# Summing the five neighbours of the local attention on GpSimd or on VectorE

**Trace summary.** The page is one execution under the profiler, slowest core; times in us unless marked ns, Lnnn a source line. Parts: engine busy times, 40 slices in busy tenths (PEclk is TensorE's granted clock), DMA queues, the critical chain, the costliest instruction groups (busy, mean ns, idle before and its releaser), DMA issues.

```text
span 2025.7 us, 30133 instructions
## 1 busy us (share of the span) xinstructions
PE 1644.2 (81%) x8264; PEld 780.2 (39%) x8264; DVE 1331.4 (66%) x2698; ACT 1040.7 (51%) x1978; POOL 715.6 (35%) x1113
## 2 busy tenths in 40 slices
PE   5657979898899889898989898998889863388773
PEld 2412423533453344335334533443233222266552
DVE  3256889598769858895988598778769211155441
ACT  1311656477467646773766477566747642232221
POOL 3101210344224423532352344235524414355553
PEclk7766989899989989998999899999879686598995
DMA  4161250533233342404341433323241100132336
GB/s 163 62 113 40 102 112 1 141 112 63 45 131 107 47 105 102 104 26 112 114 95 29 125 120 55 55 104 111 44 110 58 34 6 0 54 52 58 63 48 178
DMA packets 125955, 162.02 MB, mean 80 GB/s; under 512 B 19116, under 2 KB 86449, under 8 KB 125798
## 3 DMA queue, kind: packets, MB, share of 16 engines
q1 hardware_dynamic: 109926, 148.61, 28.5%
q0 software_dynamic: 13568, 7.31, 2.7%
q10 hardware_dynamic: 2304, 4.20, 0.5%
HBM read 103.36 MB, written 58.52 MB: 80 GB/s over the span
## 4 chain that ended last, share of the span: by engine, by line
PE 48%; DVE 15%; DMA 9%; issue 8%; POOL 8%; SPq 6%; ACT 5%; DVEq 0%; POOLq 0%; ACTq 0%
PE bank L1270 10%; PE bank L1239 9%; PE bank L1258 8%; PE bank L1196 5%; DVE gmax L1703 5%; POOL t_d L1107 5%; PE bank L1117 3%; PE bank L1297 2%; ACT prob L1503 2%; SPq L896 2%; DMA parts_d<-parts 2%; PE bank L1307 2%; DMA ql_tok<-ql_d 2%; PE bank L1188 2%; DMA k_stack<-parts_d 1%
## 5 line engine op out<-in xcount | busy, mean ns | idle before, releaser
L1503 ACT ACTIVATE prob<-bank 128x512 f32<-128x512 f32 x1024 | 572.1, 595 | 318.0 <-PE bank L1258 315.8
L1703 DVE TENSOR_REDUCE gmax<-bank 128x1 f32<-128x512 f32 x1024 | 658.1, 681 | 82.3 <-PE bank L1239 80.2
L1239 PE MATMUL bank<-k_stack,q_stack 96*128 96x512 bf16 x1024 | 407.1, 401 | 67.5 <-DVE gmax L1703 34.6
L1258 PE MATMUL bank<-q_stack,k_stack 99*128 99x512 bf16 x1024 | 393.2, 399 | 44.3 <-ACT prob L1503 32.5
L1270 PE MATMUL bank<-prob,v_tok 128*32 128x512 f32 x2048 | 283.7, 627 | 0.0
L1239 PEld LDWEIGHTS bank<-k_stack,q_stack 96*128 96x128 bf16 x1024 | 101.6, 99 | 373.3 <-DVE gmax L1703 265.6
L1258 PEld LDWEIGHTS bank<-q_stack,k_stack 99*128 99x128 bf16 x1024 | 99.1, 99 | 221.2 <-ACT prob L1503 159.1
L1016 POOL TENSOR_TENSOR mv<-stats 128x4 f32<-128x4 f32 x64 | 13.0, 203 | 481.8 <-DVE stats L1675 481.8
L1051 POOL TENSOR_TENSOR lprod<-ql_tok,kv_win 128x640 f32<-128x640 f32 x64 | 101.6, 1608 | 219.8 <-DMA ql_tok<-ql_d 215.6
L1107 POOL DMA_INDIRECT t_d<-v_tok,token_e x80 | 132.0, 1650 | 106.5 <-DVE v_tok L1901 76.3
L1058 POOL TENSOR_TENSOR lprod<-ls,kv_win 128x640 f32<-128x640 f32 x64 | 85.6, 1358 | 237.0 <-DVE ls L1758 237.0
(11 more groups left out here) (210 smaller groups left out, 2450.4 us busy)
## 6 DMA issues: line engine op xcount, KB each, us to landing
kv_win<-kv_d SPq DMA_DIRECT2D x32, 1280.0 KB, 5.5
parts_d<-parts SPq DMA_DIRECT2D x16, 768.0 KB, 3.6
q_stack<-parts_d SPq DMA_DIRECT2D x96, 128.0 KB, 5.9
k_stack<-parts_d SPq DMA_DIRECT2D x96, 128.0 KB, 6.4
kv_d<-lqkv SPq DMA_DIRECT2D x64, 128.0 KB, 2.2
rows_d<-rows SPq DMA_DIRECT2D x10, 528.0 KB
cprob<-rows_d SPq DMA_DIRECT2D x8, 660.0 KB, 4.5
x_cm<-in_x_dram SPq DMA_DIRECT2D x8, 512.0 KB, 5.1
```

Source lines behind the costliest of these rows:

```text
L1239: mm(max_ps[max_bank(n)][:, :], q_stack[quad][0:KROWS, h, i * P:(i + 1) * P], k_stack[quad][0:KROWS, h, j * HN:(j + 1) * HN], start=True, ...
L1258: mm(score_ps[n % 2][:, :], k_stack[quad][0:KM, h, j * P:(j + 1) * P], q_stack[quad][0:KM, h, half * HN:(half + 1) * HN], start=True, stop ...
L1503: nc.scalar.activation(prob[:, g % 2, h, :], score_ps[n % 2][:, :], ACT.Exp).then_inc(exp_made, 1)
L1703: v.tensor_reduce(gmax[:, h, i, j:j + 1], max_ps[max_bank(n)][:, :], AX.X, ALU.max)\
```

**Old kernel.**

| what | value |
|---|---|
| median of three runs | 2027.45 us |
| the profiled execution, its own time | 2027.68 us |
| its span in the trace | 2025.7 us |
| mean granted TensorE clock | 0.877 |
| TensorE busy (matmuls) | 1644.2 us, 81% |
| VectorE (DVE) busy | 1331.4 us, 66% |
| ScalarE (ACT) busy | 1040.7 us, 51% |
| GpSimd (POOL) busy | 715.6 us, 35% |
| busy between 800 and 1000 us | TensorE 182.16, VectorE 162.77, ScalarE 128.35, GpSimd 74.25 us |

**Computes.**

```python
k_win = jnp.stack([kp[:, j:j + Sq] for j in range(WINDOW)], axis=2)
v_win = jnp.stack([vp[:, j:j + Sq] for j in range(WINDOW)], axis=2)
scores = jnp.einsum('bshd,bswhd->bshw', q, k_win) / np.sqrt(hd).astype(np.float32)
scores = jnp.where(valid[None, :, None, :], scores, -jnp.inf)
attn = jax.nn.softmax(scores, axis=-1)
o = jnp.einsum('bshw,bswhd->bshd', attn, v_win).reshape(Bq, Sq, D)
return o @ out_w.T + out_b
```

**Change tried.** The strided reduction of `lprod` over its five neighbours, one VectorE instruction for each pair of tiles, becomes three additions of contiguous rows on GpSimd: two pairs of neighbours at once, then their sum, then the fifth. A new semaphore orders them. The wait for the transposes of the picture before, ahead of the first write to `ol_tok`, moves to GpSimd as well, and the scheduler's entry for the step names the other engine and 2.7 us.

```diff
-    "local_out": [("dve", 2.3, 0.2)],
+    "local_out": [("pool", 2.7, 0.2)],
...
+            def local_out(b, g):
+                after(pool, lpv_made, b * 4 + g + 1)
+                pool.tensor_tensor(lprod[:, :, 0:2, :], lprod[:, :, 0:2, :], lprod[:, :, 2:4, :], ALU.add)\
+                    .then_inc(lsum_made, 1)
+                after(pool, lsum_made, b * 8 + 2 * g + 1)
+                pool.tensor_tensor(lprod[:, :, 0, :], lprod[:, :, 0, :], lprod[:, :, 1, :], ALU.add)\
+                    .then_inc(lsum_made, 1)
+                after(pool, lsum_made, b * 8 + 2 * g + 2)
+                if g == 0 and not (isinstance(b, int) and b == 0):
+                    after(pool, tail_full, tail_count(b - 1, ("o_channels", 1, 1)) + 1)
+                pool.tensor_tensor(ol_tok[:, 2 * g:2 * g + 2, :], lprod[:, :, 0, :], lprod[:, :, 4, :], ALU.add)\
+                    .then_inc(ol_made, 1)
...
-            def local_out(b, g):
-                after(dve, lpv_made, b * 4 + g + 1)
-                if g == 0 and not (isinstance(b, int) and b == 0):
-                    after(dve, tail_full, tail_count(b - 1, ("o_channels", 1, 1)) + 1)
-                v.tensor_reduce(ol_tok[:, 2 * g:2 * g + 2, :],
-                                lprod[:, :, :, :].rearrange("p i w c -> p i c w"), AX.X, ALU.add).then_inc(ol_made, 1)
```

More of the change, by code:

```diff
@@ L642, in hybrid_kernel @@
         ol_made = sem("ol_made")
+        lsum_made = sem("lsum_made")
         tail_full = sem("tail_full")
@@ L1095, in route @@
                         .then_inc(rows_out, 16)
-            walk("pool", pool, dict(stats_t=stats_t, local_dot=local_dot, local_sum=local_sum, bias=bias, stats_u=stats_u,
+            walk("pool", pool, dict(stats_t=stats_t, local_dot=local_dot, local_sum=local_sum, local_out=local_out, bias=bias, stats_u=stats_u,
                             norm_u=norm_u, stats_v=stats_v, norm_v=norm_v, stats_t2=stats_t2, route=route))
@@ L1869, in _ @@
                            max_tile=max_tile, guard=guard, guard_rows=guard_rows, o_tokens=o_tokens, local_max=local_max,
-                           local_sum=local_sum, local_out=local_out, fuse1=fuse1, ffn1=ffn1, fuse2=fuse2,
+                           local_sum=local_sum, fuse1=fuse1, ffn1=ffn1, fuse2=fuse2,
                            ffn2=ffn2, stats_u=stats_u, stats_v=stats_v,
```

**Estimate beforehand.** The prediction took no single engine to set the pace, the chain of waits changing between TensorE and VectorE. A 17 us gain less 10 us on GpSimd left about 7 us: 2019 us, 8 times in 10 between 2001 and 2036.

**After the run.** Slower: a run takes 1.5% more time than it did.

The changed kernel takes 2058.57 us (median of nine runs, 2044.53 to 2065.67) against 2027.09 us of the kernel before (ten runs, 2022.02 to 2032.16). The ratio is 1.0147, with a 95% interval of 1.0121 to 1.0173: slower by some 31 us.

The account below looks back on a forecast made before the run.

Parts of the forecast that it names:

- a microsecond of VectorE's work weighs 0.23, so that the move wins 17 us: VectorE over the whole span: 0.23 per microsecond from its chain share; 76.1 us of sums removed would win 17 us.
- one sum of each picture stands on the chain with 2.13 us: VectorE, one picture's chain: one of four sums stands on it with 2.13 us; eight pictures would make 17 us.
- The work of the additions on GpSimd, estimated at 97 us with their waits: GpSimd, three additions per pair of tiles: 3.0 us with two waits of 0.15 us, 97 us in all.
- 10 us of them come back on the path: GpSimd's added work: outside the gathers at the end it weighs about a tenth, so 10 us of the gain are lost.
- the norm of the tail is delayed behind the third pair's products: GpSimd at 1014.58 us: the norm TensorE waits for follows the products at once, so additions delay it; no separate size.
- the static orders add or take as much again, 7 us: All engines: orders replanned from the new costs may add or take about as much as the net gain, about 7 us.
- The strongest way to the other side, GpSimd held by the wait for TensorE's transposes: First pair's last addition waits, holding GpSimd's next statistics and norms: 2 to 3 us more per picture, 2037 us; slower overall 0.26.

**Why the prediction was wrong.**

**Main cause.** The kernel became slower by some 31 us because the changed entry in the scheduler's table gave TensorE, VectorE, ScalarE and the DMA queue other static orders. With the sum on GpSimd and the old orders for everything else the kernel took 2031.12 us, with the new orders 2058.57: 27.4 us by the orders, some 4 by the move. With no work moved at all and the entry changed from 2.3 to 2.4 us it took 2055.11 us, a ratio of 1.014 to the kernel before.

**That a microsecond of VectorE's work weighs 0.23, so that the move wins 17 us: failed.** With the orders kept, the move won nothing (ratio 1.0022, interval 1.0002 to 1.0042). Counting all of VectorE's time on the chain and dividing by its busy time gives no price for one instruction there. VectorE's waits for TensorE grew from 80.2 to 103.6 us, TensorE's weight loads waited only 11.8 us less for the maxima, and VectorE's busy time fell by 57.8 us rather than 76.1. That one sum of each picture stands on the chain with 2.13 us was a true reading: in the whole trace before, sums hold 15.8 us of the chain. That their removal would win 17 us did not follow from it.

**The work of the additions on GpSimd, estimated at 97 us with their waits: right.** In the changed kernel they were busy for 93.9 us, with 5.5 us idle ahead of the second and third, 99.4 us in all. Undisturbed, the shorter two took 0.72 to 0.73 us each for the 0.74 forecast. (The terms as forecast, 1.28, twice 0.74 and twice 0.15 us, make 98 us over 32 pairs, and 2027.45 less 7 is 2020, not 2019; both slips are too small to matter.) That 10 us of them come back on the path was not measured by itself; the move with its gain and its cost came to 4 us slower, where 7 us faster was forecast.

**That the norm of the tail is delayed behind the third pair's products: did not happen.** The scheduler put the additions behind both halves of that norm: the first starts at 1035.22 us, the norm's last instruction at 1033.98. What they did delay, with the old orders kept, is the second pair's product of queries and keys: it starts 9.2 us behind the first pair's products of weights and values, where it was 6.9.

**That the static orders add or take as much again, 7 us: the step that failed most.** The term was mis-sized: it measured 27.4 us with the sum on GpSimd. The diff's first line changes a table from which the orders of all engines are made, and this was treated as a margin around the sum. The six kernels run with other orders than before's, the change included, took 2047.97 to 2090.13 us, and none was as fast as the kernel before. They lost in different places. ScalarE makes no exponential of a global score tile for a while at the border of two passes of the loop; in the changed kernel this pause was 35.0 us, before 28.3, and the stretch between two pauses 159.9 us, before 161.0. A kernel whose scheduler favoured the steps of the newest picture had a pause of 30.6 us and a stretch of 169.2 us, and took 2070.09 us. So no single wait is the cause.

**The strongest way to the other side, GpSimd held by the wait for TensorE's transposes: did not happen.** The last additions had 3.0 us of idle time ahead of them over all 32. The time foretold for it, 2037 us, lay on the right side for a reason that had no part in it.

**What stays open.** What makes the orders of the kernel before better than the others is not shown, beyond the place where each loses. That its table was adjusted until the orders came out well would fit the 28 us for a tenth of a microsecond, but no run shows it. On the chain of waits, time in which the trace shows no wait ("issue") holds 8% before and 10% with the sum moved and the orders kept, but 15 to 20% in the six kernels with other orders; what it is stays open. Nor was the change of orders tried for one engine alone.

**What to carry to other kernels.**

Where a table of costs feeds a list scheduler, an edit of an entry is a change of its own, with a size of its own: here 28 us for a tenth of a microsecond. Time a move of work with the orders held, and the new orders apart from it, before giving either the credit. Before pricing an instruction by its engine's share of the chain, look at what the engine would wait for next if the instruction were gone.

**What the runs showed of the hardware.**

One of VectorE's instructions with two SBUF operands and GpSimd's tensor instructions hold each other up; whether VectorE's others do is not shown. `hid<-tanh_t,half_t` takes 0.69 us by itself. Between 360 and 1560 us of the kernel before it took over 0.8 us in 14 of 54 cases, and each of the 14 overlapped one of GpSimd's tensor instructions; of the 40 others one did, with 0.77 us. The case at 1027.06 us took 1.75 us and ended 0.55 us after GpSimd's second product, at 1028.81 behind 1028.26. With the sum moved to GpSimd and the orders kept it was 28 of 54, all with an overlap; of the 26 others 9 had one, and in five of these GpSimd was the one held up: a 128x256 addition that started some 0.1 us behind `hid` took 1.16 to 1.18 us, and 0.72 alone. So the wait runs both ways; the first of the two 128x256 additions took 0.963 us in the mean there. The maxima that read PSUM were not touched (681 ns in the mean before, 681 with the sum moved and the orders kept, 682 with the new orders).

The Trainium skill, in "GPSIMD Engine Reference", section "Key points", says that GpSimd shares its SBUF interfaces with VectorE, with contention against VectorE instructions that have two SBUF inputs. The 28 slow cases, each with an overlap, agree.
